# Another order of work around the first ups of each mixture, narrower value products and later bookkeeping

### What does this kernel compute?

```
x = x + tanh(g_xattn[0]) * mha(layernorm(x), ctx, mask)               # 16 heads of 8
x = x + tanh(g_ffn[0])   * top2_mixture(layernorm(x))                  # 8 experts, silu(gate) * up   (mixture f=0)
x = x + tanh(g_xattn[1]) * mha(layernorm(x), ctx, mask)
x = x + tanh(g_ffn[1])   * (self_attention(ln(x)) + top2_linear_experts(ln(x)))
x = x + tanh(g_xattn[2]) * mha(layernorm(x), ctx)                      # no projections of q, k, v
x = x + tanh(g_ffn[2])   * expert_choice(layernorm(x))                 # 16 experts, 2 * 64 / 16 -> 32 tokens of each group (f=1)
x = x + tanh(g_xattn[3]) * one_head_attention(layernorm(x), ctx)
x = x + tanh(g_ffn[3])   * (t + top2_mixture(rms(t))), t = layernorm(x) # 8 experts, swiglu             (f=2)

# expert choice, router of f=1
logits  = silu(t @ router_w1) @ router_w2
probs   = softmax(logits over the experts' tokens)
weights, tokens = top_k(probs, capacity)                               # then weighted sum of the chosen rows
```

### What does the change do?

It has six parts. (1) In `ffn(0)` and `ffn(2)` the first expert's row of weights comes by DMA like the others, in place of eight products and two copies, and the transposition of the table of weights is one up product earlier. (2) The value products of the attentions take only the heads that a half of the partitions keeps, 64 columns in place of 128. (3) Three blocks of keys of the second attention are built ahead of it. (4) From the fourth attention to the second mixture, ScalarE copies the last tile ahead of the router's activations, and TensorE makes the router's products between the two early ups; VectorE's order follows. (5) In `ffn(2)` GpSimd adds the normed `x` (`normed_x_added`) behind the last expert's low parts. (6) The copies to `w_up_hi` of the second pair come one step earlier in `ffn(0)` and `ffn(2)`.

```diff
 # SyncE, ffn
                 sp.wait_ge(comb_stored, 16 * (f + 1))
+                if f != 1:
+                    spread(0, 0)
                 spread(1, 1)
 # TensorE
-                        for rows in (slice(0, S), slice(S, P)):
-                            last = mm(bank[banks[n % 2]][rows, i * P:(i + 1) * P], src[:, b * S:(b + 1) * S], w)
+                        for p2 in range(2):
+                            heads = w.rearrange("p (n i c) -> p n i c", i=2, c=2 * DK)[:, :, p2, :]
+                            last = mm(bank[banks[n % 2]][p2 * S:(p2 + 1) * S, i * S:(i + 1) * S], src[:, b * S:(b + 1) * S], heads)
...
-                    pe.wait_ge(row_ready, 2 * f + 2)
+                    if f == 1:
+                        pe.wait_ge(row_ready, 2)
+                    else:
+                        pe.wait_ge(tiles_ready, (1, 0, 2)[f])
...
-                if n == 3:
+                if n == 2:
                     combine_tiles(1)
-                    first_row(0)
...
             router_hidden(1)
-            early_ups(1, states[1])
-
+            early_ups(1, states[1], range(1))
             for half in range(2):
                 pe.wait_ge(r1_ready, half + 1)
...
             last.then_inc(r2_psum, 1)
+            early_ups(1, states[1], range(1, 2))
...
-                if n == 3:
+                if n == 2:
                     combine_tiles(3)
-                    first_row(2)
 # ScalarE
-                    if k == 3 and f == 1:
-                        router_hidden(0)
...
-                            if j == 3 * chunks:
+                            between(j)
+                            if j == 3 * chunks - (f != 1):
                                 split_up(f, 1, 0)
-                            between(j)
...
             mha(2, 3, while_draining=early_splits(1))
+            router_hidden(0)
+            router_hidden(1)
+            silu(1, states[1], 0, 0)
             split_x(1, 1)
-            silu(1, states[1], 0, 0)
-            router_hidden(1)
             silu(1, states[1], 0, 1)
...
                     tiles_copied(2)
-                    row_halves(2)
 # GpSimd
                     def body(e, first, last):
+                        plain(e, first, last)
                         if last:
                             normed_x_added()
-                        plain(e, first, last)
...
+            first_keys()
             rstd_of(2)
             mha(1)
 # VectorE, router of f=1
                     .then_inc(r2_ready, 1)
+                product(1, states[1], 0, 0)
                 dve.wait_ge(r2T_psum, 1)
...
+                split_x(1, 1)
+                product(1, states[1], 0, 1)
                 dve.wait_ge(act_to_dve, 4)
...
-            split_x(1, 1)
-            for j in range(2):
-                product(1, states[1], 0, j)
             choice_router(lambda j: product(1, states[1], 0, 2 + j))
```

More of the change, by code:

```diff
@@ L207, in rows_before @@
     for g in range(f):
-        slots = 2 if g == 1 else 4
-        count += sum(1 for n in range(1, FFN_DENSE[g]) if n % slots == row)
+        if g == 1:
+            count += sum(1 for n in range(1, FFN_DENSE[g]) if n % 2 == row)
+        else:
+            count += sum(1 for n in range(FFN_DENSE[g]) if n % 4 == row)
     return count
@@ L379, in build @@
         xT_psum, xT_ready = sem("xT_psum"), sem("xT_ready")
-        blocks_ready, scores_done, max_ready = (sem(n) for n in ("blocks_ready", "scores_done", "max_ready"))
+        blocks_ready, scores_done, max_ready = (sem(n) for n in ("query_blocks_ready", "scores_done", "max_ready"))
+        keys_ready = sem("key_blocks_ready")
         raw_ready, high_ready, signs_ready = sem("raw_max_ready"), sem("max_high_ready"), sem("signs_ready")
@@ L430, in wait_for_weights @@
                 return
-            if isinstance(e, int) and e == 0 and slot == 0:
-                eng.wait_ge(row_ready, 2 * f + half + 1)
+            if f == 1 and e == 0 and slot == 0:
+                eng.wait_ge(row_ready, half + 1)
             elif half == 0 and f == 1:
@@ L436, in wait_for_weights @@
                 n = 2 * e + slot
-                eng.wait_ge(comb_loaded[n % 4], 16 * (rows_before(f, n % 4) + n // 4 + (1 if n % 4 else 0)))
+                eng.wait_ge(comb_loaded[n % 4], 16 * (rows_before(f, n % 4) + n // 4 + 1))
         def xT_bank(m, t):
@@ L475, in value_source @@
         def value_source(b, p2):
-            return bank[b][p2 * S:(p2 + 1) * S, :].rearrange("p (n i j c) -> p n i j c", i=2, j=2, c=DK)[:, :, p2, :, :]
+            return bank[b][p2 * S:(p2 + 1) * S, 0:HALF // 2].rearrange("p (n j c) -> p n j c", j=2, c=DK)
         def tok(ap, p=P):
@@ L721, in scores @@
                         keep_warm((6, 3)[g - begin - 1], 3 if m == 2 and g - begin == 1 else 6)
-                    pe.wait_ge(blocks_ready, 2 * g + 2)
+                    pe.wait_ge(keys_ready, g + 1)
+                    pe.wait_ge(blocks_ready, g + 1)
                     after(pe, raw_ready, 2 * g)
@@ L849, in router, with first_row @@
                     last.then_inc(logit_psum, 1)
[L851 to L857, removed]
+            def first_row():
+                pe.wait_ge(rsel_ready, 1)
                 for half in range(2):
-                    if half == 1 and f != 1:
-                        pe.wait_ge(tiles_ready, (1, 0, 2)[f])
                     for i in range(4):
                         t = 4 * half + i
[L863 to L867, removed]
+                        last = mm(bank[6 + half][:, i * P:(i + 1) * P], const[:, C_ID + t:C_ID + t + 1].broadcast_to([P, P]),
+                                  rsel[:, :, :])
                     last.then_inc(row_psum, 1)
@@ L936, in up, with early_ups @@
                 last.then_inc(up_psum, 1)
-            def early_ups(f, state):
-                for j, (k, c) in enumerate(pair_order(f, 0)[:EARLY_UPS[f]]):
-                    up(f, state, 0, j, k, c)
+            def early_ups(f, state, which):
+                for j in which:
+                    up(f, state, 0, j, *pair_order(f, 0)[j])
             def tile_sums(f, t, p2=None):
@@ L1221, in choice @@
                     choice_places()
-                    first_row(1)
+                    first_row()
                     choice_weights()
@@ L1461, in exp_of_logits, with row_halves @@
                 act.activation(e_logits[:, tiles, :], e_logits[:, tiles, :], ACT.Exp).then_inc(act_to_dve, 1)
-            def row_halves(f):
+            def row_halves():
                 for half in range(2):
-                    act.wait_ge(row_psum, 2 * f + half + 1)
+                    act.wait_ge(row_psum, half + 1)
                     act.copy(comb_row[:, 0, half * HALF:(half + 1) * HALF], bank[6 + half][:, :]).then_inc(row_ready, 1)
@@ L1505, in rows_0 @@
             def rows_0(j):
-                if j == 3:
+                if j == 2:
                     tiles_copied(1)
-                    row_halves(0)
             ffn(0, states[0], rows_0)
@@ L1567, in rows_1 @@
                     act.copy(sel_tok, bank[4][:, 0:P]).then_inc(sel_copied, 1)
-                    row_halves(1)
+                    row_halves()
                     act.wait_ge(weight_psum, 1)
@@ L1660, in roots_and_shift, with key_block, first_keys @@
                         pool.tensor_tensor(shift[:, ts], minus_mean[:, ts], dst[:, ts], ALU.mult).then_inc(shift_ready, 1)
+            def key_block(m, t, g):
+                after(pool, shifted_psum, 4 * (g - 2))
+                k_src = (kT[:, 0, :], kT[:, 1, :], kT[:, 0, :], ctxT)[m]
+                pool.tensor_tensor(k_blk[:, g % 3, :, :].rearrange("p b (i k) -> p b i k", i=QUAD),
+                                   k_src[:, t * P:(t + 1) * P].rearrange("p (b k) -> p b k", b=2).unsqueeze(2)
+                                   .broadcast_to([P, 2, QUAD, S]),
+                                   const[:, C_PM:C_PM + QUAD].unsqueeze(1).unsqueeze(3).broadcast_to([P, 2, QUAD, S]),
+                                   ALU.mult).then_inc(keys_ready, 1)
+            def first_keys():
+                pool.wait_ge(k1_ready, 2)
+                for t in range(3):
+                    key_block(1, t, NT + t)
             def mha(*calls, while_draining=None):
@@ L1669, in blocks @@
                         pool.wait_ge(proj_ready, (8, 10, 14)[m])
+                    if m != 1 or t > 2:
+                        key_block(m, t, g)
                     after(pool, shifted_psum, 4 * (g - 2))
-                    q_src, k_src = ((qT, kT[:, 0, :]), (qT, kT[:, 1, :]), (qT, kT[:, 0, :]), (xT, ctxT))[m]
+                    q_src = (qT, qT, qT, xT)[m]
                     cols = slice(t * P, (t + 1) * P)
[L1673 to L1677, removed]
                     if g == 0:
@@ L1715, in mha @@
                 pool.wait_ge(proj_ready, (2, 9, 12)[calls[0]])
-                if calls[0] == 1:
-                    pool.wait_ge(k1_ready, 2)
                 pipeline(calls, tile_step, while_draining)
```

### What did one profiled run look like?

One profiled execution on the slowest core, in us unless ns is written; L12 is line 12 of the kernel. 1 busy time (PEld: TensorE's weight loads), 2 busy tenths in 40 slices (PEclk: granted clock), 3 DMA queues, 4 the chain that ended last, 5 costly groups with the idle time before them and its releaser, 6 DMA issues.

```text
span 501.9 us, 14537 instructions
## 1 busy us (share of the span) xinstructions
PE 465.1 (93%) x5976; PEld 350.5 (70%) x5991; DVE 326.6 (65%) x756; ACT 232.2 (46%) x537; POOL 164.5 (33%) x263
## 2 busy tenths in 40 slices
PE   8999899998998999999878999999997888999976
PEld 3667567884775466777646877877875456898966
DVE  6887456664674888888527855544532675787855
ACT  1436653303456322767655334444433356556531
POOL 4446511315463403888520212222211210211920
PEclk9999999999999999999889999999999999999989
DMA  8990005430000000000100212211102101043211
GB/s 283 325 169 5 23 1 161 138 117 19 5 3 3 2 0 3 4 5 3 44 1 1 89 38 65 65 56 50 46 24 86 42 2 44 24 142 121 69 38 54
DMA packets 29186, 29.71 MB, mean 59 GB/s; under 512 B 2224, under 2 KB 25280, under 8 KB 29120
## 3 DMA queue, kind: packets, MB, share of 16 engines
q1 hardware_dynamic: 27952, 27.18, 18.6%
q10 hardware_dynamic: 1168, 1.60, 1.0%
HBM read 28.17 MB, written 0.59 MB: 57 GB/s over the span
## 4 chain that ended last, share of the span: by engine, by line
PE 73%; POOL 7%; issue 7%; DVE 6%; ACT 5%; DMA 0%; POOLq 0%; ACTq 0%; DVEq 0%
PE psum L614 70%; POOL w_up_lo L1724 1%; POOL rstd_slot L1710 1%; POOL x_tok L1756 1%; PE psum L751 1%; DVE stats L1857 1%; PE psum L1089 1%; DVE x_norm L1867 1%; PE psum L623 1%; POOL shift_slot L1712 1%; POOL x_tok L1695 1%; DVE x_tok L2068 1%; DMA w_dn<-in_L_ffn_down_proj 0%; PE psum L831 0%; ACT act_out L1445 0%
## 5 line engine op out<-in xcount | busy, mean ns | idle before, releaser
L1724 POOL TENSOR_TENSOR w_up_lo<-w_up,w_up_hi 128x512 fp32r<-128x512 f32 (+1 forms) x32 | 38.7, 1212 | 201.9 <-ACT w_up_hi L1399 126.3
L614 PEld LDWEIGHTS psum<-w_dn,hid 128*32 128x32 f32 (+1 forms) x1344 | 80.3, 138 | 12.2 <-issue 7.1
L614 PE MATMUL psum<-w_dn,hid 128*32 128x128 f32 (+1 forms) x1344 | 85.5, 276 | 3.1 <-issue 1.8
L614 PE MATMUL psum<-xT_hi,w_up_lo 128*128 128x512 f32 x136 | 60.5, 445 | 7.5 <-POOL w_up_lo L1724 3.2
L1879 DVE TENSOR_REDUCE raw_max<-psum 128x8 f32<-128x512 f32 x64 | 41.2, 686 | 21.1 <-PE psum L614 20.9
L614 PE MATMUL psum<-xT_lo,w_up_hi 128*128 128x512 f32 x136 | 54.1, 398 | 0.0
L614 PE MATMUL psum<-xT_hi,w_up_hi 128*128 128x512 f32 x136 | 54.0, 397 | 0.0
L1376 ACT ACTIVATE probsT<-psum 128x1024 f32<-128x1024 f32 x32 | 32.8, 1025 | 43.4 <-PE psum L614 43.3
L2140 DVE TENSOR_TENSOR hid<-act_out,psum 128x512 f32<-128x512 f32 x28 | 19.3, 688 | 37.2 <-ACT act_out L1548 37.1
L1673 POOL TENSOR_TENSOR k_blk<-kT,const 128x512 f32<-128x512 f32 x24 | 25.0, 1041 | 50.1 <-PE psum L614 38.2
L614 PE MATMUL psum<-zero_bf 128*128 128x512 bf16 x140 | 37.8, 405 | 1.7 <-POOL zero_bf L1632 0.9
(11 more groups left out here) (234 smaller groups left out, 963.2 us busy)
## 6 DMA issues: line engine op xcount, KB each, us to landing
comb_row<-combine SPq DMA_DIRECT2D x15, 512.0 KB, 4.2
v_blk<-in_value_zeros SPq DMA_DIRECT2D x2, 2048.0 KB, 17.8
w_up<-in_L_ffn_w SPq DMA_DIRECT2D x32, 128.0 KB, 2.3
w_dn<-in_L_ffn_w SPq DMA_DIRECT2D x16, 128.0 KB, 2.2
w_up<-in_L_ffn_mlp_w SPq DMA_DIRECT2D x8, 256.0 KB, 2.7
hid<-in_ctx SPq DMA_DIRECT2D x2, 512.0 KB, 15.9
w_up<-in_L_ffn_gate_up_proj SPq DMA_DIRECT2D x8, 128.0 KB, 2.6
w_dn<-in_L_ffn_mlp_w SPq DMA_DIRECT2D x8, 128.0 KB, 2.2
```

The lines of the kernel that those rows point to most:

```text
L614: return nc.tensor.matmul(o, l, r, start=start, stop=stop)
L1724: pool.tensor_tensor(w_up_lo[:, slot, 0:m], w_up[:, slot, 0:m], w_up_hi[:, slot, 0:m].bitcast(F32), ALU.subtract).then_inc(w_lo_ready[f], 1)
```

### What were the times without the change?

| what | value |
|---|---|
| time, median of 3 (lowest, highest) | 503.69 us (501.24, 507.57) |
| profiled execution: its time / its span | 503.73 / 501.9 us |
| PE / DVE / ACT / POOL busy | 93% / 65% / 46% / 33% |
| chain that ended last | PE 73%, POOL 7%, issue 7%, DVE 6%, ACT 5% |
| `comb_row` from DRAM, issue to landing | 4.2 us, median of 15 |
| granted TensorE clock | 0.989 mean |

### Faster or slower?

New time over old: 0.9693, so faster.

| | before | after |
|---|---|---|
| time, median | 503.99 us (501.24 to 507.57, 4 runs) | 488.56 us (487.91 to 489.84, 4 runs) |
| ratio after / before | | 0.9693, 95% interval 0.9628 to 0.9758 |
| span of the profiled execution | 501.9 us | 486.9 us |
| mean granted TensorE clock, profiled execution | 0.989 | 0.999 |

The kernel is 3.1% faster, 15.4 us. From the page of the kernel after: span, the busy shares and the granted clock of TensorE in 40 slices, and the chain that ended last, by engine.

The account below looks back on a forecast made before the run. The prediction took TensorE to bound the kernel nearly everywhere, so the parts add. They summed to 11.0 us, of which it took 10 off 503.7 and predicted 493.5 us, range 489.5 to 499.

Parts of the forecast that it names:

- The end of `ffn(2)`: In ffn(2), TensorE's 2.8 us wait for the low part of the last weights, behind GpSimd's normed x, closes: 2.7 us.
- Fourth attention to second mixture: At the fourth attention's end, TensorE's 1.67 us wait for the last tile's copy, behind the router's activation, shrinks: 1.1 us.
- The first expert's row: Its eight products vanish: about 2.2 us in ffn(0); in ffn(2), with the idle time behind them, about 3.3.
- The way to the other side: The row from DRAM comes late, margin about 1 us; if 7 us late in both mixtures, about 507 us.
- Value products: In the attentions, two groups take perhaps 1.2 us in place of 1.97; two or three pairs on the path: 1.5.
- Key blocks: Building key blocks of the second attention earlier gives 0.2 us, as TensorE is filled with other products there.
- the next wait: Some of the 11.0 us sum would be lost to whichever wait comes next, so only 10 was taken off.

### Why was the prediction wrong, and what it had right?

The forecast was 493.5 us, range 489.5 to 499; measured were 488.56. Its direction held, and so did its list of parts but for one of 0.5 us; its sum was 11.0 us, of which it took 10, and the kernel gained 15.4.

**The main cause of the measured outcome.** TensorE bounds the kernel, and the change took products and waits out of its stream at the borders of the stages; this is worth about 11 to 12 us. The rest, about 3 to 4 us, is the granted clock: the mean of a run was 0.996 to 1.000 in the kernel after, and 0.992 in the median of 17 runs of the kernel before. The first number: with products on zeros put into three holes of the kernel before, and no wait shortened, eight runs had a mean clock of 1.000 and took 499.14 us in the median; the one run of the kernel after at 1.000 took 487.91, so 11.2 less. At 0.996 three runs of the kernel before took 500.70, 501.05 and 501.53 us and two of the kernel after 488.43 and 489.84, so 12.0 between the means. The second: the same products on zeros took the time from 502.79 to 499.51 us, and the mean clock reached 1.000 in 8 of 12 runs, which it did in none of 17 runs without them. So filling these holes kept the clock up in most runs. The change closes two of these three holes; how much of the clock each one keeps was not told apart.

**The step that failed: holes were priced by their idle time, at an unchanged clock.** The forecast gave each part what it takes from TensorE's stream or from a hole in it, and nothing for the speed of the products behind the hole. The end of `ffn(2)` was put at 2.7 us, the wait for the low part of the last weights. It gave 4.5: with GpSimd's normed x ahead of the low parts again, and nothing else changed, the kernel took 494.17 us, and in the profiled execution this stretch grew by 4.43 us, of which 2.75 was the idle time and some 1.6 the slower products behind it (one every 0.43 us in place of 0.24, granted clock 0.65 in those 4 us). The trace of before shows it too: 0.62, 0.66 and 0.64 in three stretches of 4 us, each behind a hole. The level itself is 0.50 in the worst 2 us, which is 1.2 of 2.4 GHz. This agrees with the Trainium skill (page "TensorE: Matmul & The Clock Gate", section "What's actually happening"), which gives these two as the only levels of the clock gate.

**Fourth attention to second mixture, forecast 1.1 us.** From the third attention to the second mixture the kernel became 4.24 us shorter, but the new order is the small part: with the old order put back alone this grew by 0.66 us and the kernel took 490.55. The wait of 1.67 us for the last tile's copy fell to 0.36, but a new one of 1.31 us for `xT_lo`, which VectorE now makes later, stands behind it. Filling the holes there in the kernel before, with the old order, shortened the stretch by 3.1 us. That is the clock again: two falls of the profiled execution of before lie there. One of them stands behind a wait of 1.55 us that the change doesn't touch and that the kernel after still has, without a fall. So part of what the two profiles show in this stretch is chance, and only the mean of many runs says what the clock is worth.

**The first expert's row, forecast 2.2 and 3.3 us.** This was right for `ffn(2)`, 3.15 in the traces, and too high for `ffn(0)`, where putting the products back cost 1.3 to 1.7. With both put back the kernel took 495.64 us, the dearest single undoing in the medians; its profiled execution has two falls of the clock, and its one run at a mean clock of 1.000 took 492.87. The way to the other side, a row that comes late from DRAM, did not happen: its load is issued at 410.33 and the first weighting is at 415.76, with no stall behind it.

**Value products, forecast 1.5 us.** They were undersized: half the columns cut two groups from 1.97 to 1.15 us (forecast 1.2), and the widths put back cost 1.64 us ahead of the third attention and 0.88 in `ffn(0)`, 2.5 together.

**The copies to `w_up_hi`, no term.** The forecast has nothing for their new place. In `ffn(1)` the copy now stands behind the copy to `v_blk` that TensorE waits for, and this wait fell from 1.25 to 0.73 us; with the old place put back it was 1.25 again.

**Key blocks, forecast 0.2 us.** Not tried alone. Ahead of the third attention 1.90 us were gained and the value products explain 1.64 of them, so 0.26 is left for the blocks and all else.

At an unchanged clock the parts come to 1.26 + 3.15 + 2.8 + 0.66 + 2.5 + 0.26 + 0.5 = 11.1 us, close to the sum of 11.0 and to the 11.2 between the runs at a mean clock of 1.000; so by this count the 1 us that was taken off for the next wait was not lost. What the range lacked was the clock.

### What carries over to other kernels?

Read the granted clock beside every hole of TensorE: a hole of 1.5 to 2.8 us could cost up to 1.6 us again in the products behind it, so price it as idle time plus that, times how often the fall comes. To learn what the clock is worth, fill the holes with products that nobody uses and compare the mean clock of many runs, not two profiles. And undo the parts of a merged change one by one: here the new order at the router was worth 0.66 us, the row by DMA, the width of the value products and the place of the normed x most of the rest.

### What did the runs show of the hardware that was not expected?

- The clock doesn't fall behind every hole. The same wait of 1.55 us in the drain of the attention was followed by a fall to 0.50 in the profiled execution of the kernel before, and of the kernel after with the row's products put back, and by none in that of the kernel after. The hole at the start of `ffn(2)`, 2.06 us of work in 4, was followed by none before and by a fall to 0.57 with the row's products put back in the kernel after.
- It also falls where TensorE was busy. With three other holes filled in the kernel before, a fall to 0.57 came at 428, when TensorE had been busy for 5.96 of the 6 us ahead of it; in the kernel after with the old order at the router, one to 0.50 came at 419, with 5.80 busy of the 6 us ahead of it (413.2 to 419.2). What decides it was not found.
- The spread of the times is mostly the clock's: 17 runs of the kernel before went from 501.05 us at a mean clock of 0.996 to 506.86 at 0.979, with a correlation of -0.93 between the two.
- fp32 products with 64 stationary columns did gain from fewer moving columns: 32 records took 1.97 us with 128 and 1.15 with 64, 62 and 36 ns each.
